# Third layer's last stage: the edge side's normalised pieces move from ACT to GpSimd, five units later

## The edit

The four instructions that write `y` leave ACT's order, where they stood in step `2u + 6` after the copy of `xT`. GpSimd runs four `tensor_scalar` (multiply by the scale, add the shift) in their place: in its loop it first issues the four gathers of unit `s`, then writes the pieces of unit `s - 5`. What the pieces wait for (the shift, and the transposes of unit `u - 2`) and who waits for them is as before, and so are the four slots of `z` and the two of `y`. The loop gets `lag=5`, so that the last five units are done. PE, DVE and the queues are not touched.

```diff
@@ layer_2_phase, gpsimd
                         for s in range(ES):
                             t.value(q["idx"], s)
                             t.value(q["add"], s - 4)
+                            t.value(q["sh"], s - 5)
+                            t.value(q["tr"], s - 7)
                         for s in range(ES):
                             if t.valid(s):
                                 pool.wait_ge(s_tp, 4)
...
                                         raw[:, s, j, :], None, R5[:, :],
                                         bass.IndirectOffsetOnAxis(ap=idx_g[:, s, j:j + 1], axis=0)).then_inc(q["gath"][s], 16)
-
-                    turns(pool, ES, E_UNITS, body)
+                            u = s - 5
+                            if t.valid(u):
+                                pool.wait_ge(s_tp, 4)
+                                t.passed(q["sh"], u)
+                                t.passed(q["tr"], u - 2)
+                                for j in range(G):
+                                    last = nc.gpsimd.tensor_scalar(rows(y[:, u % 2, :])[:, j, :], rows(z[:, u % 4, :])[:, j, :],
+                                                                   e_rs[:, u % 4, j:j + 1], e_sh[:, u % 4, j:j + 1], ALU.mult, ALU.add)
+                                last.then_inc(q["y"][u], 1)
+
+                    turns(pool, ES, E_UNITS, body, lag=5)
@@ layer_2_phase, scalar
-                            u = half(h, 6)
-                            if u is not None and te.valid(u):
-                                te.passed(q["sh"], u)
-                                te.passed(q["tr"], u - 2)
-                                norm_pieces(q, "y", u, z[:, u % 4, :], y[:, u % 2, :], e_rs[:, u % 4, :], e_sh[:, u % 4, :])
```

## The computation

```python
h = x @ W_self1 + mx @ W_neigh1 + b1
h = h / jnp.maximum(jnp.linalg.norm(h, axis=1, keepdims=True), 1e-12)
h = jax.nn.relu(h)
sm = jax.ops.segment_sum(h[src], dst, num_segments=n)
mean = sm / jnp.maximum(deg, 1.0)
h2 = h @ W_self2 + mean @ W_neigh2 + b2
y = jax.nn.relu(h2)
# around it
x = _layernorm(x + y, axis=-1)    # (x - m) / sqrt(v + eps)
```

## Baseline

| | |
|---|---|
| measured time, median of 3 | 8074.65 us (8067.21 to 8077.23) |
| the profiled execution's own time | 8087.15 us |
| its span | 8085.5 us |
| PE / DVE / ACT / GpSimd busy, whole span | 71% / 63% / 53% / 70% |
| the stage of the change (first to last start of its gathers) | 4874.2 to 5858.4 us |

### Profiler output for the unedited kernel

The page is one execution under the profiler, slowest core; times in us unless marked ns, Lnnn a source line. Parts: engine busy times, 40 slices in busy tenths (PEclk is TensorE's granted clock), DMA queues, the critical chain, the costliest instruction groups (busy, mean ns, idle before and its releaser), DMA issues. The chain is left out here.

```text
span 8085.5 us, 145599 instructions
## 1 busy us (share of the span) xinstructions
PE 5730.4 (71%) x31574; PEld 4031.4 (50%) x31574; DVE 5132.6 (63%) x14004; ACT 4325.1 (53%) x10294; POOL 5651.2 (70%) x4924
## 2 busy tenths in 40 slices
PE   0222226778777768877777787888867777799998
PEld 0222225556666546655555565666633333455554
DVE  1212223444444447777777776777777787799999
ACT  0000001225444446678888897888843333377777
POOL 0777777777777777656666654444457777799999
PEclk9855558999989989999999999999989999899999
DMA  9888875679999968888888888888832333344443
GB/s 312 316 283 290 292 273 175 206 218 340 326 328 338 326 221 293 284 272 261 271 268 276 274 266 292 308 307 309 307 100 85 93 95 93 99 148 146 146 147 121
DMA packets 1312683, 1921.79 MB, mean 238 GB/s; under 512 B 170061, under 2 KB 633905, under 8 KB 1312400
## 3 DMA queue, kind: packets, MB, share of 16 engines
q1 hardware_dynamic: 1100230, 1472.67, 54.3%
q0 software_dynamic: 150528, 289.36, 12.2%
q10 hardware_dynamic: 61690, 157.43, 5.3%
HBM read 1036.71 MB, written 929.98 MB: 243 GB/s over the span
## 5 line engine op out<-in xcount | busy, mean ns | idle before, releaser
L682 POOL DMA_INDIRECT T<-hop_rows,idx_s x784 | 882.8, 1126 | 420.6 <-issue 214.7
L673 POOL DMA_INDIRECT hop_raw<-R,idx_g x784 | 816.0, 1041 | 423.1 <-issue 353.9
L1656 POOL DMA_INDIRECT layer_raw<-R,idx_g x392 | 447.7, 1142 | 547.0 <-issue 537.4
L793 PE MATMUL ps<-ident,first_raw 128*128 128x128 f32 x392 | 109.1, 433 | 811.0 <-DMA first_raw<-in_x_dram,idx_g 811.0
L673 POOL DMA_INDIRECT first_raw<-in_x_dram,idx_g x392 | 419.0, 1069 | 229.6 <-issue 123.8
L814 ACT COPY first_xt<-ps 128x512 f32<-128x512 f32 x98 | 57.4, 586 | 975.2 <-PE ps L793 975.2
L2140 POOL TENSOR_TENSOR inv_root<-f_var,minus_half 128x12 f32<-128x12 f32 x204 | 478.2, 2344 | 57.0 <-DVE f_var L2281 57.0
L1894 POOL DMA_INDIRECT T<-att_rows,idx_s x392 | 432.5, 1103 | 121.8 <-issue 117.9
L841 DVE COPY first_rows<-row_place 128x16 f32 (+1 forms) x98 | 18.2, 186 | 785.3 <-PE ps L800 785.3
L1885 POOL DMA_INDIRECT s_h<-xa,idx_t x392 | 389.3, 993 | 178.7 <-issue 126.8
L649 POOL DMA_INDIRECT edges_raw<-R,idx_g x392 | 418.1, 1067 | 128.4 <-issue 106.4
(11 more groups left out here) (302 smaller groups left out, 20218.9 us busy)
## 6 DMA issues: line engine op xcount, KB each, us to landing
T<-fill SPq DMA_DIRECT2D x196, 512.0 KB
T<-fill ACTq DMA_DIRECT2D x196, 512.0 KB
hop_na<-T SPq DMA_DIRECT2D x392, 256.0 KB
layer_nag<-T SPq DMA_DIRECT2D x196, 512.0 KB
T<-fill ACTq DMA_DIRECT2D x196, 264.0 KB
hop_nag<-T SPq DMA_DIRECT2D x196, 264.0 KB
f_ag<-T SPq DMA_DIRECT2D x196, 264.0 KB
R<-edges_rows SPq DMA_DIRECT2D x196, 256.0 KB, 4.3
```

The lines of the kernel that those rows point to most:

```text
L673: nc.gpsimd.indirect_dma_start(raw[:, s, j, :], None, from_table[:, :], bass.IndirectOffsetOnAxis(ap=idx_g[:, s, j:j + 1], axis=0)).then_i ...
L682: nc.gpsimd.indirect_dma_start(to_table[:, :], bass.IndirectOffsetOnAxis(ap=idx_s[:, u % 4, j:j + 1], axis=0), rows_out[:, u % 4, j, :], None,
L1656: nc.gpsimd.indirect_dma_start(raw[:, s, j, :], None, R5[:, :], bass.IndirectOffsetOnAxis(ap=idx_g[:, s, j:j + 1], axis=0)).then_inc(q["ga ...
```

## On the chip

Slower: a run takes 12.5% more time than it did.

The changed kernel takes 9083.42 us (median, 9062.76 to 9089.62), against 8070.93 us of the kernel before on the same chip: ratio 1.1251, 95% interval 1.1229 to 1.1272, 1012 us slower. The predicted 8885 us had the direction, but the time lies above the range (8770 to 9010).

The account below looks back on a forecast made before the run. A closed loop once per edge unit was to bound the kernel: handovers of 18.2 us plus 0.6 us for lower PE clock, 18.8 instead of 10.1 us on 93 units, +810 us, giving 8885 us, range 8770 to 9010.

Parts of the forecast that it names:

- load alone would gain: ACT, busy 86%, hands 1.66 us of pieces per edge unit to GpSimd, idle over half the time; by load a gain.
- ACT's relief: On ACT, 1.66 us of pieces per edge unit go away; if pieces are in time, this shortens the pair.
- at most 0.6 us per pair: Upper limit on what relieving ACT saves per pair if the pieces come in time; kernel then near 8020 us.
- the ring: Closed loop through ACT, DVE, GpSimd and PE, once per edge unit: 18.2 us, 18.8 with less clock, instead of 10.1.
- four terms: Loop parts from nrel to the pieces' end: 1.9 us, 3.9 us, about 6.3 us and about 1.9 us.
- nrel to root: On ACT, from nrel to its root: 1.9 us, as the pieces no longer stand between.
- root to index copy: From ACT's root to DVE's next copy of a gather index: 3.9 us.
- copy to the end of the gathers: From DVE's index copy to the end of GpSimd's four gathers: about 6.3 us with the mean gather of 1.14 us.
- PE's clock after the wait: PE, waiting half of the time, may be granted less clock than 0.97; put at 0.6 us per turn.
- from the transposes to nrel: On PE, transposes 0.7 us, then 3.5 us from its next step to ACT's nrel.
- The other side: DVE gets so far ahead of PE that the pieces are in time; kernel near 8020 us; faster 2%.

## Looking back

### Why the prediction was wrong in size, and what the change did

**The main cause.** GpSimd writes the four normalised pieces of edge unit u behind its gathers of unit u+5. DVE copies the index of those gathers only in its step 2u+8, while PE wants the pieces in its step 2u+7. PE stands still for them 9.1 us in each pair of node units, and since DVE cannot come to the next index copy without PE's later products, this closes a ring of 21.05 us where a pair took 10.1 us. With DVE copying each index one unit earlier, and nothing else different from the changed kernel, it took 8020.91 us instead of 9083.42; with the pieces three units behind instead of five it took 7972.97 us. Both are faster than the kernel before (ratios 0.9937 and 0.9877). So GpSimd as the engine is not the cause, and the distance of five units matters mainly because it puts the pieces behind a late index: with the index one unit earlier, five units took 48 us more than three.

**Right: load alone would gain.** The prediction saw ACT's relief as a gain that the order takes away. With the order mended a gain of up to 102 us appeared. DVE's longest wait for ACT's root (of a node unit's row norm) fell from 3.9 us before to 1.1 us with the pieces three units behind, which fits ACT's relief; no run measured it by itself. The prediction allowed at most 0.6 us per pair. From the first to the last start of a gather it took 893.0 us with the pieces three units behind (4849.8 to 5742.8) and 984.2 us before, 0.94 us less over each of 97 distances. So that bound was too low, by 0.3 us. The DMA engines were 0.90 busy in a pair of 10.1 us before, 9.1 us of work; an estimate from these two gives room for 1.0 us, and with the pieces three units behind they were 0.98 busy.

**Right: the ring and its members.** The prediction named ACT's root, DVE's index copy, four gathers, four pieces, PE's transposes and nrel (ACT's first instruction on PE's product), and the trace after shows them one behind the other. Moving three of the four gathers behind the pieces gave 315 us back.

**Right in size: four terms.** Predicted and, in the turn of the changed kernel from 5619.50 to 5640.57 us, measured: nrel to root 1.9 and 1.91 us; root to index copy 3.9 and 3.78; copy to the end of the gathers 6.3 and 7.21; pieces 1.9 and 1.82 with the handover. Only the gathers are off by more than 0.2 us in this turn, and they vary: 5.65 to 7.36 us over 37 turns, 6.55 on average. Together the four are 14.0 us as predicted and 14.1 us as the mean of those turns.

**Wrong: PE's clock after the wait.** This is the term of the sum that failed. The prediction gave 4.2 us from the transposes to nrel, and 0.6 us because PE "may be granted less clock than 0.97", 4.8 us together. Measured are 6.35 us in the turn from 5634.22, 6.92 in the one before it (5612.58 to 5619.50), and 6.92 on average over 37 turns. The missing 2.12 us on 93 pairs are 197 us, and 8885 was too low by 198 us. The granted clock of the stretch is 0.72 on average, but the mean hides where it is low: PE had nothing to do for 8.0 to 10.1 us, then its transposes took 1.11 us instead of 0.60, its eight matmuls with ones 1.71 instead of 1.05 and its eight matmuls on nrel 2.06 instead of 1.14. That is the level of 1.2 GHz, in the part of its work for which the ring waits; the same matmuls with ones took 1.05 us again at 5620.72, at 2.4 GHz. With useless matmuls on PE during its wait the kernel took 8915.62 us, 168 us less than the changed kernel, at a granted clock of 0.94; there the path from the transposes to nrel was 3.78 us in one pair, 5.44 us in another and 4.93 us on average over 29.

The Trainium skill, "TensorE: Matmul & The Clock Gate", Part 1, states that the throttled state is the default and that activity releases it. The trace agrees: the matmuls with ones took 1.71 us right after the wait and 1.05 us in PE's next step.

**The other side.** The prediction's way to a faster kernel was that DVE runs far enough ahead to have the pieces in time. That did not happen: DVE waited 6.3 to 6.4 us for ACT's root and 5.9 to 7.1 us for PE in the same turns.

### What to carry to other kernels

When work moves into another engine's fixed order, list what the instructions ahead of it there wait for, and at which step of the pipeline each of those comes; if one comes later than the step in which the moved result is wanted, and its maker waits in turn for the engine that wants the result, as here, the engines close into a ring, and its length is a sum of handovers, whatever room each engine has. Sum the ring with the clock that PE will have right after its wait, not with the mean of the stretch. And then look whether the input that comes late (here an index copy of 0.15 us) can be made earlier, before the move is given up.

### What the runs showed of the hardware that was not expected

GpSimd and DVE slow each other where GpSimd's pieces meet DVE instructions that read two operands from SBUF. In the changed kernel, where DVE mostly waits while GpSimd writes the pieces, one piece takes 441 ns on average. With the pieces behind the first gather, the mean is 811 ns. The groups of that run, 5240 to 5640 us (count, busy us, mean ns), and two of its lines in the view by tile (min/median/max ns):

```profile
L1666 POOL TENSOR_SCALAR layer_y<-layer_z,layer_rs,layer_sh 128x128 f32<-128x128 f32 x90 | 72.3, 811 | 0.9
```

```profile
L1666 POOL TENSOR_SCALAR layer_y<-layer_z,layer_rs,layer_sh x392: 437/457/2302, 4894.6 to 6568.5; 128x128 f32<-128x128 f32 x196
```

```profile
L1832 DVE TENSOR_TENSOR layer_z<-layer_acc,layer_raw x98: 681/1025/1034, 4866.6 to 6555.8; 128x512 f32<-128x512 f32 x98
```

The mean of 811 ns is a mixture, as the median of 457 shows. 210 of the 392 pieces took less than 500 ns. Those that lay beside DVE's statistics alone (78 pieces) took 438 ns on average; those that lay beside two of DVE's additions took 945 ns (80 pieces, the additions of L1832 and L1837) or 1393 ns (83 pieces, L1837 and L1843). Where a piece met only the first addition, L1832, it took 447 ns (81 pieces), and there it was the addition that grew: it has a median of 1025 ns, and 684 ns in the changed kernel.

The Trainium skill, "GPSIMD Engine Reference", section 1, states that GpSimd shares its SBUF interfaces with VectorE, with contention for DVE instructions that have two SBUF inputs. This trace agrees, 945 and 1393 against 438 ns. With the pieces three units behind, the mean was 526 ns, and that kernel was still the fastest.

Without the waits the stage also moves more than it seemed to be able to: 341 GB/s with the DMA engines 0.98 busy and a granted clock of 1.00, against 307 GB/s, 0.90 and 0.97 before.
